# Causal attention of two layers: a unit's four score heads in four row tiles

## The edit

All eight score matmuls of a unit are issued one after the other, over the four row tiles, and the masks of the two pairs after them. They wait for the exponentials of both pairs of the unit before. TensorE's order in a unit becomes: first third of the transposes, back to rows, lane step, weighing of the unit before, scores of the next unit, second and last third. ScalarE's and VectorE's orders are changed to go with it: ScalarE copies the first third, the unit before, and the second third before the next unit's first exponentials, and the last third between its two exponentials; VectorE makes the outputs ahead of the tops.

```diff
--- before.py
+++ after.py
@@ -1265,16 +1265,16 @@
                     for u in range(U):
                         if u:
                             read_lane(t, before, (u - 1, 1))
+                        if u >= 2:
+                            outputs(t, u - 2)
+                        elif not first:
+                            outputs(before, U - 2 + u)
                         for p in range(2):
                             if u + 1 < U:
                                 tops(t, u + 1, p)
                             elif more:
                                 tops(Turn(t.i + 1, "mid"), 0, p)
                             if p == 0:
-                                if u >= 2:
-                                    outputs(t, u - 2)
-                                elif not first:
-                                    outputs(before, U - 2 + u)
                                 read_lane(t, before, (u, 0))
                         if not inner and u in (5, 6):
                             finish(t.i, 0, u - 5)
@@ -1352,28 +1352,28 @@
                     elif before is not None:
                         eng.wait_ge(*read(before, before.tags[-1]))
 
-                def scores(t, before, u, p):
+                def scores(t, before, u):
                     g, n = u % GROUPS, u // GROUPS
-                    if u == 0 and p == 0:
+                    if u == 0:
                         eng.wait_ge(*read(before, (LAST_QK, 0)))
-                    elif u == GROUPS and p == 0:
+                    elif u == GROUPS:
                         eng.wait_ge(*read(t, (LAST_QK, 1)))
                     if u:
-                        eng.wait_ge(prob_ready, pair(t, u - 1, p))
+                        eng.wait_ge(prob_ready, pair(t, u - 1, 1))
                     elif t.kind != "first":
-                        eng.wait_ge(prob_ready, pair(before, U - 1, p))
-                    heads = (2 * p, 2 * p + 1)
+                        eng.wait_ge(prob_ready, pair(before, U - 1, 1))
                     for lo, hi, keys in ((0, P, P), (P, KEYS, SEQ)):
-                        for r in heads:
+                        for r in range(4):
                             rows = slice(32 * r, 32 * r + 32)
                             q = qT[n][rows, g, 0:P] if lo == 0 else qT[n][rows, g, P:SEQ]
                             eng.matmul(pS[:, r, lo:hi], q, kT[n][rows, g // IN_PACK, 0:keys], start=(lo == 0), stop=True,
                                        skip_group_check=lo > 0, tile_position=(32 * r, 0))
-                    for r in heads:
-                        for lo in (0, 2 * P):
-                            ins = eng.matmul(pS[:, r, lo:lo + P], ident16[:, :], mask[:, :], start=False, stop=True,
-                                             skip_group_check=True)
-                    ins.then_inc(scores_in_psum, 1)
+                    for p in range(2):
+                        for r in (2 * p, 2 * p + 1):
+                            for lo in (0, 2 * P):
+                                ins = eng.matmul(pS[:, r, lo:lo + P], ident16[:, :], mask[:, :], start=False, stop=True,
+                                                 skip_group_check=True)
+                        ins.then_inc(scores_in_psum, 1)
 
                 def back_to_rows(t, u):
                     eng.wait_ge(unit_copied, unit(t, u))
@@ -1474,22 +1474,21 @@
                 def turn(t, before):
                     more, first = t.kind != "last", t.kind == "first"
                     for u in range(U):
-                        for p in range(2):
-                            if u + 1 < U:
-                                scores(t, before, u + 1, p)
-                            elif more:
-                                scores(Turn(t.i + 1, "mid"), t, 0, p)
-                            transposes(t, before, u, p)
-                            if p == 0:
-                                if u >= 2:
-                                    back_to_rows(t, u - 2)
-                                elif not first:
-                                    back_to_rows(before, U - 2 + u)
-                                lane_step(t, before, (u, 0))
+                        transposes(t, before, u, 0)
+                        if u >= 2:
+                            back_to_rows(t, u - 2)
+                        elif not first:
+                            back_to_rows(before, U - 2 + u)
+                        lane_step(t, before, (u, 0))
                         if u:
                             weigh(t, before, u - 1)
                         elif not first:
                             weigh(before, None, U - 1)
+                        if u + 1 < U:
+                            scores(t, before, u + 1)
+                        elif more:
+                            scores(Turn(t.i + 1, "mid"), t, 0)
+                        transposes(t, before, u, 1)
                         transposes(t, before, u, 2)
                         lane_step(t, before, (u, 1))
 
@@ -1501,8 +1500,7 @@
                 for tag in START[1:-1]:
                     project(START_TURN, None, START_TURN, *tag)
                 rows_in(START_TURN, None, 0, 1)
-                for p in range(2):
-                    scores(Turn(0, "first"), START_TURN, 0, p)
+                scores(Turn(0, "first"), START_TURN, 0)
                 turns(eng, turn)
                 end = Turn(S.turns - 1, "last")
                 back_to_rows(end, U - 2)
@@ -1546,17 +1544,19 @@
                             copy_rows(t, ("o", 1), oT[1])
                         if inner and u == 7:
                             copy_rows(t, ("o", 0), oT[0])
+                        copy_probs(t, u, 0)
+                        if u:
+                            copy_unit(t, u - 1)
+                        elif not first:
+                            copy_unit(before, U - 1)
+                        copy_probs(t, u, 1)
                         for p in range(2):
-                            copy_probs(t, u, p)
                             if u + 1 < U:
                                 exps(t, u + 1, p)
                             elif more:
                                 exps(Turn(t.i + 1, "mid"), 0, p)
-                        if u:
-                            copy_unit(t, u - 1)
-                        elif not first:
-                            copy_unit(before, U - 1)
-                        copy_probs(t, u, 2)
+                            if p == 0:
+                                copy_probs(t, u, 2)
 
                 copy_rows(START_TURN, ("x", 0), S.xT[0])
                 for p in range(2):
```

## What the kernel has to compute

```python
# layer 0 (layer 3 adds an ALiBi bias to the scores, and has no output projection)
q, k, v = jnp.split(x @ c_attn_w, 3, axis=-1)
att = jnp.einsum('bhqd,bhkd->bhqk', q, k) / jnp.sqrt(hd)
att = jnp.where(causal, att, -jnp.inf)
att = jax.nn.softmax(att, axis=-1)
y = jnp.einsum('bhqk,bhkd->bhqd', att, v)
```

## Where the time went without the edit

| | before |
|---|---|
| time, median of 3 runs | 8824.16 us (8823.74 to 8831.35) |
| the profiled execution | 8823.62 us |
| its span in the trace | 8821.8 us |
| TensorE matmul busy | 7830.5 us (89%) |
| TensorE weight loads busy | 5558.5 us (63%) |
| VectorE busy | 6446.9 us (73%) |
| ScalarE busy | 5625.4 us (64%) |
| GpSimd busy | 1520.0 us (17%) |
| mean granted TensorE clock | 0.958 of full |

### Profiler output for the unedited kernel

How to read it: one execution, slowest core, us unless ns; L and a number is a source line. 1 busy time by engine, 2 the same in 40 slices (tenths; PEclk the granted TensorE clock), 3 DMA queues, 4 the chain that set the end, 5 groups by cost and what they waited for, 6 DMA issues and landing times. The chain is left out here.

```text
span 8821.8 us, 153462 instructions
## 1 busy us (share of the span) xinstructions
PE 7830.5 (89%) x54122; PEld 5558.5 (63%) x54138; DVE 6446.9 (73%) x12740; ACT 5625.4 (64%) x10035; POOL 1520.0 (17%) x1289
## 2 busy tenths in 40 slices
PE   7888887999997888888889998588888888889998
PEld 6677766666673444444467776466666666666667
DVE  8999998776567999999933333777765666676777
ACT  7888887888346778787834443255553555537886
POOL 0000000000220000000011111244431334310002
PEclk9999998999998999999989999799999999999999
DMA  1000000000000222222210000000000000000000
GB/s 50 0 0 0 0 0 1 0 0 0 0 0 31 80 82 81 82 82 80 74 66 0 0 0 16 0 0 0 0 0 5 0 0 0 0 0 1 0 0 20
DMA packets 54594, 166.00 MB, mean 19 GB/s; under 512 B 7658, under 2 KB 31936, under 8 KB 37696
## 3 DMA queue, kind: packets, MB, share of 16 engines
q1 hardware_dynamic: 54464, 164.27, 5.3%
HBM read 155.84 MB, written 8.42 MB: 19 GB/s over the span
## 5 line engine op out<-in xcount | busy, mean ns | idle before, releaser
L979 ACT ACTIVATE l1f_hT<-l1f_pH,l1f_b 128x512 f32<-128x512 f32 x512 | 351.9, 687 | 563.1 <-PE l1f_pH L892 554.8
L469 DVE TENSOR_TENSOR_SCAN l0a_state<-l0a_decay,l0a_drive 128x1024 f32<-128x1024 f32 x256 | 584.5, 2283 | 39.4 <-ACT l0a_decay L697 39.4
L2702 POOL TENSOR_TENSOR l2t_inv<-l2t_n,minus_half 128x16 f32<-128x16 f32 x128 | 420.0, 3282 | 1032.5 <-DVE l2t_n L2601 1032.2
L1981 PEld LDWEIGHTS l1a_p<-l1a_prod,ident 128*128 128x128 f32 x4096 | 472.3, 193 | 167.1 <-DVE l1a_prod L1856 127.0
L824 DVE SCALAR_TENSOR_TENSOR l1f_r<-l1f_pY,l1f_gates,l1f_r 128x128 f32<-128x128 f32 x512 | 144.1, 344 | 591.1 <-PE l1f_pY L900 591.1
L1981 PE MATMUL l1a_p<-l1a_prod,ident 128*128 128x128 f32 x4096 | 489.8, 278 | 75.4 <-DVE l1a_prod L1856 70.7
L582 PE MATMUL l0a_pY<-l0a_prod,ident 128*128 128x256 f32 x2048 | 537.6, 410 | 0.1
L688 ACT ACTIVATE l0a_dta<-l0a_dt,l0a_a_floor,l0a_a_half 128x255 f32<-128x255 f32 x1024 | 528.1, 589 | 0.8
L900 PEld LDWEIGHTS l1f_pY<-shared,l1f_hT 128*128 128x128 f32 x4096 | 471.3, 192 | 33.5 <-issue 31.6
L900 PE MATMUL l1f_pY<-shared,l1f_hT 128*128 128x128 f32 x4096 | 478.4, 276 | 0.0
L892 PE MATMUL l1f_pH<-l1f_xT,shared 128*128 128x512 f32 x1024 | 463.3, 595 | 0.0
(11 more groups left out here) (497 smaller groups left out, 20398.2 us busy)
## 6 DMA issues: line engine op xcount, KB each, us to landing
l1a_window<-val_rows SPq DMA_DIRECT2D x128, 1024.0 KB, 4.7
val_rows<-l1a_val SPq DMA_DIRECT2D x32, 128.0 KB, 1.9
shared<-L_ffn_W SPq DMA_DIRECT2D x1, 2048.0 KB
out<-rows SPq DMA_DIRECT2D x1, 2048.0 KB, 8.7
out<-rows SPq DMA_DIRECT2D x1, 1280.0 KB, 6.0
l0a_w_conv<-L_attn_conv_w SPq DMA_DIRECT2D x1, 1024.0 KB, 5.0
l0a_pick<-bc_pick SPq DMA_DIRECT2D x1, 1024.0 KB, 6.7
shared<-L_ffn_w SPq DMA_DIRECT2D x1, 1024.0 KB, 6.5
```

The costliest lines, as they stand in the source:

```text
L469: chain.link(eng.tensor_tensor_scan(out=state[k][:, :, :].rearrange("p g s -> p (g s)"), data0=decay[k][:, :, :].rearrange("p g s -> p (g ...
L979: eng.activation(hT[e % 2][:, c, :], pH[k % 4][:, :], ACT.Gelu, bias=b1[:, k:k + 1] if has_bias else 0.0).then_inc(h_ready, 1)
L1981: ins = eng.matmul(p4[:, t * P:(t + 1) * P], core.ident[:, :], prod[k][:, j, :], start=(k == 0 and j == 0), stop=(k == 1 and j == RUN - 1))
L2702: eng.tensor_tensor(inv[t][:, :], n2[t][:, :], core.minus_half[:, 0:2 * H], ALU.pow).then_inc(inv_ready, 1)
```

## Timing with the edit

| | before | after |
|---|---|---|
| median time | 8824.1 us | 9352.36 us |
| lowest to highest | 8823.74 to 8831.35 us | 9323.27 to 9365.59 us |
| span of the profiled execution | 8821.8 us | 9338.7 us |
| TensorE matmul busy | 7830.5 us | 7719.1 us |
| VectorE / ScalarE busy | 6446.9 / 5625.4 us | 6425.0 / 5618.9 us |

The account below looks back on a forecast made before the run. The prediction took a serial loop through the single pS, not TensorE, to bound the changed attention stages: 6.5 us a unit against 5.5, 1.0 us times 256 units is 250 us more, so 9070 us, range 8950 to 9190 us.

Parts of the forecast that it names:

- TensorE bounds these stages before the change, and falls to some 75% busy: Two attention stages: TensorE, busy throughout layer 0's steady stretch, sets about 5.5 us a unit; afterwards some 75% busy.
- Four heads take 1.15 us up to the masks, nearly 0.6 us saved: TensorE's scores: two pairs take 1.72 us, four row tiles 1.15 us with weight loads queueing; nearly 0.6 us saved per unit.
- The join and the single score tile make a serial loop: Attention units: with only one pS, the next unit's scores wait for this unit's second exponentials; nothing staggers the pairs.
- The loop takes 6.5 us: From one unit's first exponentials to the next one's: 6.4 us with hand-overs, plus 0.1 us, against 5.5 us.
- small hand-overs: Between the links of a unit's loop: hand-overs of about 0.3 us, included in 6.4 us.
- 0.1 us to the weighing behind VectorE's outputs: Before the scores: VectorE's later outputs hold up the weighing in some units; 0.1 us added to the loop.
- The way to the other side, 8680 us, if TensorE still bounds: Attention units: scores overlap fully, ScalarE's copies hide in waits; about 4.95 us a unit, about 8680 us; faster given 0.11.
- The range of 8950 to 9190 us: Whole kernel's time: 9070 us predicted, range 8950 to 9190 us; slower given 0.86.

## Review

### Why the prediction was wrong

The main cause of the loss of 528 us: the scores of all four heads now wait until ScalarE has read the whole of the only score tile in PSUM, so scores, tops, first and second exponentials run as one serial loop in each of 256 units, and whatever TensorE has in its queue ahead of the scores adds to that loop. With the scores still joined and that other work moved behind them, 451 us of the loss went away. TensorE's work per unit shrank, but TensorE no longer sets the pace: in the stretch from 1600 to 2100 us it was busy for 342 us of 500, where it had been busy throughout.

The runs divide the loss of about 525 us in steps. With the lane steps of a unit's first half (projections and row transposes of other sequences) moved behind the scores, and VectorE's reading of them behind both tops, the changed kernel took 9172 us instead of 9352: 181 us. With the transposes back to rows and the weighing moved behind them as well, and VectorE's and ScalarE's orders to match, it took 8901 us: 270 us more. The remaining 74 us over the kernel before is the loop that is left: 5.8 to 5.9 us a unit against 5.5 to 5.6. These steps include what each gives back of the clock. One thing was left that could move: ScalarE's copy of the last third, between the two exponentials of a unit. The second exponentials start 0.33 us after the first end, though their inputs are ready. Taken over 256 units that is 84 us by estimate, about what remained; a kernel with this copy moved was not run, so it is open whether the joined scores must lose at all.

Point by point:

- *TensorE bounds these stages before the change, and falls to some 75% busy.* Right in the first: it was busy for 500.00 us of 500 in layer 0. It fell further than forecast, to 342 us of 500 in layer 0 and 334 us in layer 3.
- *Four heads take 1.15 us up to the masks, nearly 0.6 us saved.* The size was off, on the cautious side: 0.87 us, so about 0.85 us of TensorE time was saved per unit. The prediction let the weight loads queue; the sixteen records of four heads covered 0.54 us, the eight of a pair 0.52 us. The saving did not help, as TensorE had stopped being the limit.
- *The join and the single score tile make a serial loop.* Right, and it is the cause. Put alone into the old orders, which have other work on the loop as well, the join cost 648 us.
- *The loop takes 6.5 us.* This is the step that failed; it measured 7.71 us in layer 0 and 7.43 us in layer 3. The sum let the scores follow the second exponentials with small hand-overs, and gave 0.1 us to the weighing behind VectorE's outputs. In fact four terms were missing or too small. (a) In units with no other work of the lane steps on the loop, at the full clock, a unit took 6.63 to 6.81 us: the scores started 1.0 to 1.1 us after the exponentials, since the weighing waits for outputs of VectorE whose input TensorE transposes only just before. (b) In units whose lane step waits for rows that ScalarE copies behind the second exponentials, the scores started 1.8 to 2.2 us after the exponentials, and the unit took 7.46 to 7.88 us. The lane steps were in the diff's order of TensorE, ahead of the weighing, and had no term in the sum. (c) Where VectorE copies a projection of q or k between the two tops, the second exponentials started 2.6 to 2.7 us after the first instead of 1.7, and the unit took 7.2 to 7.5 us. (d) The granted clock, 1.00 before, was 0.91 and 0.95 on average over 500 us of each stage. Where it was at its lower level the scores took 1.60 us up to the masks instead of 0.87. Averaged over the eight unit positions, the shortest units came to 7.33 us in layer 0 and 7.18 us in layer 3, so 0.4 and 0.25 us a unit are an estimate of the clock's share. The other links of the loop were shorter than forecast: in one unit of 7.47 us of layer 0 all but the 1.80 us ahead of the scores add up to 5.67 us, where the prediction's terms add up to 6.14 us. So the miss at that one place was larger than the miss of the sum, and that the plain units of (a) came near 6.5 us is in part luck.
- *The way to the other side, 8680 us, if TensorE still bounds.* It was not reached: the best order tried took 8901 us, as the loop of six links (scores, masks, tops, first exponentials, copy of a third, second exponentials) adds up to more than TensorE's old work per unit. Whether a second score tile would let the saving through was not tried; pS takes four banks and the other tiles of the stage four.
- *The range of 8950 to 9190 us* was too narrow for a sum in which each term left out is multiplied by 256.

The tempting reading that it is the wait for both exponentials in itself fails. With two pairs again, each with its own wait, at the place of the joined scores the kernel took 9884 us, and with the first pair back in its old place but the new order of ScalarE 9537 us. Place and order decide what is on the loop. Both kernels also ran at a lower granted clock, 0.71 and 0.80 between 1600 and 2100 us, which is a part of their times.

### What to carry to other kernels

Before joining work to make one engine faster, list every instruction of each in-order queue between the last reader of a single buffer and its next writer: all of it becomes part of the loop, waits of neighbours included, and the loop's length has to be less than the busiest engine's work per unit. If it is not, the saving is worth nothing, and if the join must stay, move all other work behind the joined step first: here that took the loss from 528 us to 74 us.

### What the runs showed of the hardware

- The third and the fourth row tile cost almost nothing. The weight loads and f32 matmuls of four heads on 4 x 32 partitions took 0.87 us up to the masks, those of two heads on 2 x 32 partitions 0.86 us. "TensorEngine Tiling (Array Packing)" of the Trainium skill says under Key Properties that different tiles can run weight loads and matmuls in parallel; the traces agree. The same page warns under PSUM Bottleneck that after a faster TensorE the copies out of PSUM may become the limit. Here no engine that reads pS was full (ScalarE was busy for 388 us of 500 with the lane steps, back to rows and weighing behind the scores); the limit that stayed was the order in which they read it.
- The granted clock was at its full level throughout the stage of layer 0 before the change, when TensorE had no gaps, and was at its lower level again and again once it had them. Two windows of the changed kernel, 20 us apart (length, busy us of TensorE, its weight loads, VectorE, ScalarE and GpSimd, then the granted clock):

```profile
1800.00:1810.00 10.00, 6.90 (x84) 4.85 (x76) 5.28 (x17) 5.91 (x16) 0.00 (x0) 1.00 0.00 0
...
1820.00:1830.00 10.00, 6.92 (x78) 5.02 (x78) 5.19 (x22) 6.25 (x17) 1.81 (x4) 0.83 0.00 0
```

- In the second, the scores ran at the lower of the two levels, 1.2 GHz, as the time from them to their masks shows (1822.28 to 1823.88, 1.60 us); TensorE had idled for 1.68 us and 1.53 us in the unit before. The timeline of the changed kernel:

```profile
1818.84 0.65 PE L1415 MATMUL l0t_pT<-ident,l0t_prob 128*128 128x128 f32 x4 [1.68 <-ACT l0t_prob L1520]
...
1821.25 0.68 PE L1399 MATMUL l0t_pO<-l0t_probT,l0t_v 128*32 128x256 f32 x8 [1.53 <-DVEq L1233]
...
1822.28 1.67 PE L1369 MATMUL l0t_pS<-l0t_kT,l0t_qT 32*128 32x128 f32 x16
...
1823.88 1.03 PE L1374 MATMUL l0t_pS<-causal,ident_bf 128*128 128x128 bf16 x8
```

- The length of the gaps does not decide it alone. TensorE had gaps of 1.57, 0.38, 0.57, 0.68 and 1.14 us between 1795 and 1806 us, and the clock stayed full; it had gaps of 1.57, 0.26, 0.57, 0.67 and 1.14 us between 1825 and 1836 us, and the lane step after the last of them ran at the lower level (1.19 us instead of 0.68 us).
- "TensorE: Matmul & The Clock Gate" of the Trainium skill, section What's actually happening, has the clock set by how busy TensorE has lately been. Between 1600 and 2100 us the runs agree only in part: TensorE was busy for 500 us at a clock of 1.00 before the change, for 397 us at 0.98 in the fastest order of the joined scores, and for 342 us at 0.91 in the changed kernel. But with the lane steps alone moved it was busy for 343 us at 0.96, and with two pairs at the changed place for 405 us at 0.71, where the low clock itself lengthens the busy time.
- A lost clock lengthens a loop that TensorE is only a part of: by estimate it cost 0.25 to 0.4 us a unit in the changed kernel. With two pairs at its place a unit took 2.2 us more, of which the second pair's scores make 0.9 us at the full clock, so the clock cost some 1.3 us more. So a chain that leaves TensorE idle can be charged a second time through the clock.
